# FFN with the activations as stationary operand: result by token, scale on VectorE, bias as a matmul, add on GpSimd

### What is the reference?

```python
h = W[x] + A[x] @ B
h = h + attention(layernorm(h))
# the feed-forward step:
alpha = mean(|w|, axis=1)                 # one scale per output feature
bw = where(w >= 0, 1, -1) * alpha
h = h + layernorm(h) @ bw.T + bias        # 512 -> 512
```

### What does the change do?

- FFN: `y2T_high` and `y2T_low` (128 features x 128 tokens) become stationary and the signs (512 columns) move, so the result is token by feature. Four-and-four matmuls for each of the two token halves, 16 a block, in place of 32.
- The bias, divided by the scale and split into a high and a low part, is added in the bank by one more matmul for each half, against a stationary operand that broadcasts one column.
- The scale is now a row over the features, the same on all partitions. It comes from an all-ones matmul over |w| in the set-up; VectorE multiplies each bank by it into `fa`, and GpSimd adds `fa` to `h`. In the last block VectorE adds too.
- The eight transposes of a block and ScalarE's scaling are gone, with their two bank fills.
- The second copy of the FFN weight is not loaded; the bias comes in, repeated on all partitions.
- Two gather tables, W|A for one half of a block and A|W for the other, with rows of 576 in place of 640 values.
- The cyclic order of all engines' steps is a new one.

```diff
-ROW = D + 2 * HALF
+ROW = D + HALF
...
+    ("dv_scan", 9, -45), ("pe_mus", 1, -12), ("act_rg", 0, -65), ("gp_kv", 1, -66), ("dv_mus", 9, -44),
...
-            sp.dma_start(wf, rows(w_ffn)).then_inc(w_f, 16)
+            sp.dma_start(bias_in, b_ffn).then_inc(w_fb, 16)
...
-                    nc.gpsimd.indirect_dma_start(h[:, q, c, :], None, tok, bass.IndirectOffsetOnAxis(ap=idx_u[:, b.off, c:c + 1], axis=0))\
+                    nc.gpsimd.indirect_dma_start(h[:, q, c * ROW:(c + 1) * ROW], None, (tok_wa, tok_aw)[c], bass.IndirectOffsetOnAxis(ap=idx_u[:, b.off, c:c + 1], axis=0))\
...
+            def add_ffn(t, c):
+
+                if last(t):
+                    return
+                emptied(pool, t, f"f{c}")
+                hc = rows_of(t.off % 4, c)
+                nc.gpsimd.tensor_tensor(hc, hc, fa[:, :], ALU.add).then_inc(p_h, 1)
...
-            def ffn_out(t, i):
-
-                if t.off > 0 and i == 0:
-                    filled(act, t + -1, "fT1")
-                w = filled(act, t, f"f{i}")
-                for g in range(2):
-                    o = 2 * i + g
-                    ins = nc.scalar.activation(fT[:, o, :], w[:, g * TB:g * TB + TB], ACT.Identity, scale=alpha[:, o:o + 1],
-                                               bias=vec_s[:, NC_FB + o:NC_FB + o + 1])
-                ins.then_inc(free[BANK[f"f{i}"]], 1)
...
-                dve.wait_ge(w_f, 32)
+                dve.wait_ge(w_f, 16)
                 nc.vector.tensor_scalar(wf_s[:, :, :], wf_t, 0.0, 0.5, ALU.is_ge, ALU.subtract).then_inc(c_f, 1)
-                nc.vector.tensor_reduce(alpha[:, :], wf, AX.X, ALU.add, apply_absolute_value=True).then_inc(c_f, 1)
-                dve.wait_ge(c_f, 2)
-                nc.vector.tensor_scalar(alpha[:, :], alpha[:, :], 2.0 / D, None, ALU.mult).then_inc(c_f, 1)
+                dve.wait_ge(c_f, 1)
+                nc.vector.tensor_tensor(wf_t, wf_t, wf_s[:, :, :].bitcast(F32), ALU.mult).then_inc(c_f, 1)
+
+            def ffn_rows():
+
+                dve.wait_ge(pe_alpha, 1)
+                dve.wait_ge(w_fb, 16)
+                dve.wait_ge(c_k, 1)
+                nc.vector.tensor_scalar(alpha[:, :], O[0][:, :], 4.0 / D, 1e-20, ALU.mult, ALU.max).then_inc(c_f, 1)
+                nc.vector.tensor_tensor(bias_col[:, :], ident[:, 0:1], ident[:, GLO:GLO + 1], ALU.add)\
+                    .then_inc(c_f, 1)
+                dve.wait_ge(c_f, 4)
+                nc.vector.reciprocal(inverse, alpha[:, :]).then_inc(c_f, 1)
...
-            def add_ffn(t, c):
-                hc, w = add_fill(t, f"fT{c}", c)
-                nc.vector.tensor_tensor(hc, hc, w[:, :], ALU.add).then_inc(free[BANK[f"fT{c}"]], 1)
+            def scale_ffn(t, c):
+
+                wait(dve, p_h, t.times(2, c))
+                w = filled(dve, t, f"f{c}")
+                nc.vector.tensor_tensor(fa[:, :], w[:, :], alpha[:, :], ALU.mult).then_inc(free[BANK[f"f{c}"]], 1)
+                if last(t):
+                    emptied(dve, t, f"f{c}")
+                    hc = rows_of(t.off % 4, c)
+                    nc.vector.tensor_tensor(hc, hc, fa[:, :], ALU.add).then_inc(p_h, 1)
...
             def scan(j, v):
+                if first(j) and v == 0:
+                    ffn_rows()
...
+            def sum_weight_sizes():
+
+                pe.wait_ge(c_one, 1)
+                pe.wait_ge(c_f, 2)
+                for k in range(KD):
+                    ins = nc.tensor.matmul(O[0][:, :], ones, wf_t[:, k, :], start=(k == 0), stop=(k == KD - 1))
+                ins.then_inc(pe_alpha, 1)
...
+                if n.off == 1:
+                    sum_weight_sizes()
...
                 w, f = fill(t, f"f{i}")
-                for g in range(2):
-                    o = 2 * i + g
-                    for k in range(KD):
-                        for y in (y2T_high, y2T_low):
-                            ins = nc.tensor.matmul(w[:, g * TB:g * TB + TB], wf_s[:, k, o * P:o * P + P],
-                                                   y[:, k, :, :].rearrange("p c t -> p (c t)"),
-                                                   start=(k == 0 and y is y2T_high), stop=(k == KD - 1 and y is y2T_low))
-                ins.then_inc(f, 1)
-
-            def turn_ffn(t, c):
-                emptied(pe, t, "f1")
-                w, f = fill(t, f"fT{c}")
-                for o in range(KD):
-                    ins = nc.tensor.transpose(w[:, o * P:o * P + P], fT[:, o, c * P:c * P + P], ident[:, :])
-                ins.then_inc(f, 1)
+                for k in range(KD):
+                    for y in (y2T_high, y2T_low):
+                        nc.tensor.matmul(w[:, :], y[:, k, i, :], wf_s[:, k, :], start=(k == 0 and y is y2T_high), stop=False)
+                nc.tensor.matmul(w[:, :], bias_col[:, 0:1].to_broadcast([P, P]), bias_s[:, :], start=False, stop=True).then_inc(f, 1)
```

More of the change, by code:

```diff
@@ new lines @@
+    ("sp_spread", 2, -23), ("pe_proj", 0, -12), ("dv_prod", 2, -45), ("act_zr", 1, -63), ("dv_scan", 10, -45),
+    ("gp_sq", 0, -67), ("pe_bs", 0, -13), ("act_c", 2, -64), ("dv_prod", 3, -45), ("sp_spread", 3, -23),
+    ("dv_prod", 4, -45), ("pe_agT", 0, -11), ("act_y", 0, -65), ("gp_gather", 0, -64), ("dv_scan", 11, -45),
+    ("pe_w2", 0, -12), ("dv_scan", 12, -45), ("sp_spread", 4, -23), ("act_t2", 0, -63), ("dv_yl", 0, -46),
+    ("gp_add", 0, -65), ("pe_lora", 0, -11), ("act_agT", 0, -62), ("dv_yl", 1, -46), ("pe_wo", 0, -14),
@@ new lines @@
+    ("dv_scan", 13, -45), ("sp_spread", 5, -23), ("gp_kv", 2, -66), ("act_bs", 0, -64), ("dv_prod", 5, -45),
+    ("pe_mus", 2, -12), ("dv_prod", 6, -45), ("act_ew", 0, -63), ("gp_gate", 0, -67), ("dv_out", 0, -46),
+    ("sp_spread", 6, -23), ("pe_wo", 1, -14), ("act_s1", 0, -62), ("dv_scan", 14, -45), ("pe_mus", 3, -12),
+    ("dv_out", 1, -46), ("gp_kv", 3, -66), ("act_c", 3, -64), ("dv_scan", 15, -45), ("sp_spread", 7, -23),
+    ("pe_proj", 1, -12), ("dv_prod", 7, -45), ("act_n1", 0, -62), ("gp_bonus", 0, -66), ("pe_mus", 4, -12),
@@ new lines @@
+    ("dv_zl", 0, -43), ("dv_gate", 0, -44), ("sp_spread", 8, -23), ("act_k", 0, -63), ("pe_xT", 0, -11), ("dv_ob", 0, -45),
+    ("gp_add", 1, -65), ("act_s2", 0, -65), ("dv_ob", 1, -45), ("pe_xT", 1, -11), ("dv_scan", 0, -44),
+    ("sp_spread", 9, -23), ("act_xT", 0, -62), ("gp_kv", 4, -66), ("pe_red", 0, -13), ("dv_scan", 1, -44),
+    ("dv_scan", 2, -44), ("act_n2", 0, -65), ("pe_pv", 0, -12), ("dv_gate", 1, -44), ("gp_add", 2, -65),
+    ("sp_spread", 10, -23), ("pe_pv", 1, -12), ("act_c", 0, -63), ("dv_mus", 0, -43), ("dv_mus", 1, -43), ("pe_yT", 0, -14),
@@ new lines @@
+    ("gp_kv", 5, -66), ("act_xT", 1, -62), ("dv_scan", 3, -44), ("sp_zg", 0, -22), ("pe_yT", 1, -14), ("dv_on", 0, -45),
+    ("act_v", 0, -63), ("gp_add", 3, -65), ("dv_prod", 0, -44), ("pe_pg", 0, -12), ("act_yT", 0, -65), ("dv_ruk", 0, -44),
+    ("sp_spread", 11, -23), ("dv_mus", 2, -43), ("pe_ffn", 0, -14), ("gp_kv", 6, -66), ("act_v", 1, -63),
+    ("dv_mus", 3, -43), ("pe_ffn", 1, -14), ("dv_agl", 0, -42), ("sp_spread", 12, -23), ("act_yT", 1, -65),
+    ("gp_add", 4, -65), ("dv_zg", 0, -43), ("pe_z", 0, -11), ("dv_scan", 4, -44), ("act_mx0", 0, -62), ("pe_red", 1, -13),
@@ new lines @@
+    ("dv_lora", 0, -42), ("sp_spread", 13, -23), ("gp_delta", 0, -64), ("act_th", 0, -63), ("dv_lora", 1, -42),
+    ("pe_red", 2, -13), ("dv_scan", 5, -44), ("act_z", 0, -62), ("gp_kv", 7, -66), ("dv_prod", 1, -44),
+    ("sp_spread", 14, -23), ("pe_red", 3, -13), ("dv_mus", 4, -43), ("act_c", 1, -63), ("pe_zr", 0, -11),
+    ("dv_mus", 5, -43), ("gp_mix0", 0, -64), ("act_store", 0, -65), ("dv_h2", 0, -45), ("sp_spread", 15, -23),
+    ("pe_pg", 1, -12), ("dv_scan", 6, -44), ("gp_h", 0, -67), ("act_d", 0, -63), ("pe_mus", 0, -11), ("dv_scan", 7, -44),
@@ L75 @@
+    ("dv_h2", 1, -45), ("sp_spread", 0, -22), ("act_sq", 0, -64), ("pe_var", 0, -13), ("gp_h", 1, -67), ("dv_mus", 6, -43),
+    ("act_zr", 0, -62), ("dv_mus", 7, -43), ("pe_zr", 1, -11), ("dv_scan", 8, -44), ("sp_spread", 1, -22),
+    ("gp_kv", 0, -65), ("act_th", 1, -63), ("pe_proj", 4, -12), ("dv_mus", 8, -43),
 ]
@@ L86 @@
     ("pe_yT", 0): ["yT0"], ("pe_yT", 1): ["yT1"], ("pe_ffn", 0): ["f0"], ("pe_ffn", 1): ["f1"],
-    ("pe_fT", 0): ["fT0"], ("pe_fT", 1): ["fT1"],
 }
@@ L148, in whole_run, with tower_kernel @@
                 pieces[what](Block(b), a)
-def tower_kernel(nc, x, tok, b_tok, vecs, wx1, wx2, wr, ww1, ww2, wk, wv, wg, wo, w_ffn, w_ffn_t, out):
+def tower_kernel(nc, x, tok_wa, tok_aw, b_tok, b_ffn, vecs, wx1, wx2, wr, ww1, ww2, wk, wv, wg, wo, w_ffn_t, out):
     ctx = ExitStack()
@@ L189, in tower_kernel @@
         gn_half = sb("gn_half", [P, 2 * VT])
-        alpha = sb("alpha", [P, KD])
+        alpha = sb("alpha", [P, D])
+        bias_s = sb("bias_s", [P, D], F32R)
+        bias_col = sb("bias_col", [P, 1], F32R)
         idx_u = sb("idx_u", [P, NBLK, TC], U32)
-        h = sb("h", [P, 4, TC, ROW])
+        h = sb("h", [P, 4, TC * ROW])
         agT = sb("agT_s", [P, P], F32R)
@@ L226, in tower_kernel @@
```

(87 more changed lines are left out.)

### What did one profiled run look like?

One profiled execution on the slowest core, in us unless ns is written; L12 is line 12 of the kernel. 1 busy time (PEld: TensorE's weight loads), 2 busy tenths in 40 slices (PEclk: granted clock), 3 DMA queues, 4 the chain that ended last, 5 costly groups with the idle time before them and its releaser, 6 DMA issues.

```text
span 1638.7 us, 28606 instructions
## 1 busy us (share of the span) xinstructions
PE 1595.7 (97%) x9834; PEld 1246.8 (76%) x9834; DVE 1504.7 (92%) x2366; ACT 1059.3 (65%) x2120; POOL 1350.9 (82%) x718
## 2 busy tenths in 40 slices
PE   6899999999999999999999999999999999999978
PEld 5777777877777787777788777778777777877756
DVE  4589999999999999999999999999999999999993
ACT  3347666776766676766667676667766666767544
POOL 4588888998888898888889888889888888988860
PEclk9999999999999999999999999999999999999999
DMA  8344465554456455446556445655544555544450
GB/s 275 72 90 78 107 134 121 113 119 92 108 118 134 113 122 102 98 105 132 122 114 131 92 100 112 134 118 116 108 99 104 126 128 111 130 98 96 95 115 26
DMA packets 169470, 184.52 MB, mean 113 GB/s; under 512 B 19440, under 2 KB 154224, under 8 KB 169200
## 3 DMA queue, kind: packets, MB, share of 16 engines
q1 hardware_dynamic: 155488, 144.95, 43.9%
q0 software_dynamic: 5120, 20.98, 4.8%
q10 hardware_dynamic: 8720, 16.78, 2.8%
HBM read 29.53 MB, written 16.78 MB: 28 GB/s over the span
## 4 chain that ended last, share of the span: by engine, by line
PE 86%; POOL 3%; DMA 3%; ACT 3%; DVE 3%; SPq 2%; issue 1%; DVEq 0%; POOLq 0%; ACTq 0%
PE W L966 33%; PE W L1170 13%; PE W L1185 7%; PE O L1130 7%; PE R L966 6%; PE W L1049 4%; PE W L1067 3%; PE W L973 3%; SPq L360 2%; PE W L1194 2%; POOL kv L433 2%; PE W L1118 2%; PE W L1110 1%; DMA state<-in_w_ffn 1%; DMA vB<-vT 1%
## 5 line engine op out<-in xcount | busy, mean ns | idle before, releaser
L892 DVE TENSOR_TENSOR_SCAN state<-DK,state,kv 128x256 f32<-128x256 f32 x1024 | 688.9, 730 | 19.4 <-POOL kv L433 18.0
L433 POOL TENSOR_TENSOR kv<-vB,kT 128x1024 f32<-128x1024 f32 x256 | 604.7, 2370 | 24.9 <-DMA vB<-vT 16.8
L422 POOL TENSOR_TENSOR mx<-mx,xT 128x1024 f32<-128x1024 f32 x160 | 349.6, 2185 | 157.0 <-DVE mx L862 156.7
L902 DVE TENSOR_TENSOR state<-state,R 128x1024 f32<-128x1024 f32 x256 | 303.8, 1207 | 22.3 <-PE R L966 21.3
L966 PE MATMUL W<-mx,wg_s 128*128 128x256 f32 x1024 | 231.4, 379 | 0.0
L966 PE MATMUL W<-mx,wv_s 128*128 128x256 f32 x1024 | 226.3, 379 | 0.3 <-ACT xT L505 0.3
L1170 PE MATMUL W<-wo_s,yT 128*128 128x512 f32 x496 | 226.3, 599 | 0.0
L862 DVE TENSOR_TENSOR mx<-W,delta 128x512 f32<-128x512 f32 x320 | 210.0, 681 | 10.6 <-PE W L1049 10.5
L966 PEld LDWEIGHTS W<-mx,wg_s 128*128 128x128 f32 x1024 | 194.4, 190 | 26.4
L966 PEld LDWEIGHTS W<-mx,wv_s 128*128 128x128 f32 x1024 | 192.2, 190 | 25.4 <-issue 0.5
L1170 PEld LDWEIGHTS W<-wo_s,yT 128*128 128x128 f32 x496 | 92.4, 196 | 95.2 <-issue 95.2
(11 more groups left out here) (130 smaller groups left out, 2976.8 us busy)
## 6 DMA issues: line engine op xcount, KB each, us to landing
vB<-vT SPq DMA_DIRECT2D x1024, 128.0 KB, 3.3
out_h<-h ACTq DMA_DIRECT2D x31, 512.0 KB, 5.0
zs<-zs SPq DMA_DIRECT2D x32, 64.0 KB, 1.9
state<-in_wx SPq DMA_DIRECT2D x1, 1280.0 KB, 7.8
h<-in_tok,idx_u POOLq DMA_INDIRECT x64, 6.0
wv_s<-in_wv SPq DMA_DIRECT2D x1, 1024.0 KB, 16.0
state<-in_w_ffn_t SPq DMA_DIRECT2D x1, 1024.0 KB, 18.5
state<-in_w_ffn SPq DMA_DIRECT2D x1, 1024.0 KB, 20.5
```

The source lines that it names most:

```text
L422: nc.gpsimd.tensor_tensor(m, m, xT[:, n.off % 2, :, 1:TB + 1], ALU.add).then_inc(p_add, 1)
L433: nc.gpsimd.tensor_tensor(kv[:, at:at + 2, :, :], vB[:, slot:slot + 2, :, :], kT[:, j.off % 2:j.off % 2 + 1, :, :].to_broadcast([P, 2, HH, ...
L892: ins = nc.vector.tensor_tensor_scan(state[:, v, hh, 1:TB + 1], d_t[:, hh, :], kv[:, v % KVRING, hh, :], state[:, v, hh, 0:1], ALU.mult, A ...
L902: nc.vector.tensor_tensor(s, s, R[:, :].rearrange("p (m a t) -> p m a t", m=1, a=HH).to_broadcast([P, 2, HH, TB]), ALU.mult)\
```

### How fast was the old version?

| | before |
|---|---|
| median of 3 runs | 1646.22 us (1641.84 to 1646.87) |
| profiled execution, its own time | 1641.28 us |
| its span | 1638.7 us |
| TensorE busy | 1595.7 us, 97% |
| VectorE busy | 1504.7 us, 92% |
| GpSimd busy | 1350.9 us, 82% |
| ScalarE busy | 1059.3 us, 65% |
| chain that ended last | TensorE 86%; GpSimd, DMA, ScalarE and VectorE 3% each |
| granted TensorE clock, mean | 0.996 |

### What was predicted before the run?

TensorE was taken to set the pace, at about 48.4 us a block. Saved transposes, 29 us, less a quarter lost in waits left 22; 2 us of set-up made 24 us less: 1622 us, range 1602 to 1639.

### Did it help?

Change in run time: +4.8%.

The changed kernel took 1724.02 us (median of 4 runs, 1722.34 to 1725.34) against 1644.22 us for the kernel before (median of 4 runs, 1641.84 to 1646.87), a ratio of 1.0484 [1.0462, 1.0507]: 80 us slower, where 24 us faster had been forecast.

A forecast was written before the change was run, and what follows sets the result against it.

The forecast's parts named there:

- That VectorE does as much as before, 46.5 us a block and 2 us behind TensorE: VectorE in the block loop: scaling replaces the add, so its work stays 46.5 us a block, 2 us behind TensorE.
- The 2 us to spare: VectorE in the steady stretch: its work was put only 2 us a block behind TensorE, which sets the pace.
- That the FFN matmuls come out even, the transposes are saved, and a quarter of the saving is lost in waits: TensorE's FFN: 18 matmuls take 3.9 us against 4.0; transposes save 29 us in 32 blocks, 22 after waits.
- That GpSimd stays under the block, at 44.7 us: GpSimd in the block loop: the add brings 2.5 us more, 44.7 in all, under a 47.5 us block.
- the forecast gain: Whole kernel: 24 us less, from 22 us in the blocks and 2 us in the set-up.
- That the set-up gets 2 us shorter: Set-up: it waits until 33.7 us for the second FFN weight, no longer loaded; this was given 2 us.
- The rival named: Block loop: FFN banks wait for VectorE, GpSimd delays keys times values, 1.3 us a block, about 1659 us; slower 0.10.

### Why was the prediction wrong?

**The main cause of the slower time is a wait inside one VectorE instruction that the change did not touch.** The split of the gate rank reads two tensors from SBUF. In the new order of steps it is issued just after GpSimd has begun a product of two SBUF tensors, and it does not finish before that product: 2.5 us instead of 0.48, in nearly every block. With its second tensor read from PSUM (the values are then wrong, and only the time is of use), and nothing else altered, it took 0.49 us at the same moment of the same GpSimd product, and the kernel took 1676.12 us instead of 1724.02: 48 of the 80 us. Moving the split alone in the kernel before, into a GpSimd add, made that kernel 42 us slower (1686.54 against 1644.90 us). The Trainium skill states the rule in "SBUF — State Buffer", section "Who interferes with whom": a VectorE instruction with two SBUF inputs contends with a GpSimd instruction that reads SBUF, since they share a read interface, while one with at most one SBUF input, outside the two-port performance modes, does not. The traces agree: 2.5 us with two, 0.49 us with one, and scans, which read the decay from PSUM, at 730 ns in both kernels.

**That VectorE does as much as before, 46.5 us a block and 2 us behind TensorE: this step failed.** The count of operations was right: the scaling takes 692 ns where the add took 680. But the sum took durations of the old order as fixed. VectorE's 579.52 us of 600, at 50.3 us a block, are 48.6 us of work a block, and 2.0 of the 2.1 us more are the split. The 2 us to spare seem not to have been spare either: with the split moved into a GpSimd add in the kernel before, it took 1.43 us more and the block 1.36 us more.

**That the FFN matmuls come out even, the transposes are saved, and a quarter of the saving is lost in waits: half right.** The transposes went, 0.93 us a block. The 18 wide matmuls took 4.38 us and not 3.9: about 0.23 us each and 0.42 for the first, where two LoRA matmuls over half the rows had suggested 0.215. The saving was 0.57 us a block, 18 us in all, and not 29. None of it reached the time: with the collision taken away the block still took 48.80 us against 48.33 before. The largest piece found is at the head means: from their start to the next on TensorE it is 1.10 us in place of 0.43, of which 0.42 us wait for the bank that VectorE's gate product frees, and that wait stays with the collision taken away (5.5 us in 600). How the rest is shared out was not isolated.

**That GpSimd stays under the block, at 44.7 us: the size was right, the use of it was not.** An add took 1285 ns (1271 forecast). That a sum of busy times fits into a block does not say that the operations fit between their neighbours: with the new FFN in the old order, GpSimd ran with gaps of at most 0.5 us from one wait of up to 4 us to the next and held 60% of the chain that ended last, VectorE waited 1.8 us a block for it, and the kernel took 1704.01 us, though the split took only 0.485 us there. So the old order would not have given the forecast gain, at least as it was fitted here.

**That the set-up gets 2 us shorter: this failed.** The signs were made at 32.16 us instead of 33.68, but the product that gives the sizes of the weights took 4.14 us where the reduction had taken 2.27. Both of its tensors lie in SBUF, it was issued at 33.41 us, and GpSimd was in an add until 35.40 us, so the same wait would fit; that was not isolated. Then 6.9 us of rows stood in front of the first scan, 3.35 us of them one reciprocal. Making these rows earlier brought the second block forward by 5.2 us. In all the first block cost 14.4 us and the end 9 us more. With the new FFN in the old order they cost only 5.8 and 2.4 us more, so the larger part of both seems to come with the new order of steps. At the end TensorE's clock has a part: after TensorE had waited 6.84 and then 1.99 us, the FFN matmuls started about 0.43 us apart until 1683.9 us and 0.23 us apart after that. The granted clock was 0.85 in the last 64 us, against 0.95 in the kernel before, so for some of that time it was at the lower of its two levels, 1.2 GHz. What the clock cost in all was not isolated.

**The rival named** (bank waits of 1.3 us a block and GpSimd holding back keys times values, 1659 us) had the right sign and not the cause. TensorE did wait 14.4 us in 600 us for VectorE, 1.2 us a block, but with the second tensor in PSUM 5.7 us of it were left; and in that stretch of the changed kernel VectorE never waited for keys times values.

In sum, of 80 us: 48 by the split, about 5 by the rows in front of the first scan (from the trace), and some 27 shown by place only (the rest of the first block, the end, and the waits that ate TensorE's saving). These 27 us keep an open cause.

### What carries over to other kernels?

Before a change of order, list the VectorE operations with both inputs in SBUF, and look at what GpSimd does at that moment: such an operation belongs where GpSimd is waiting, best right ahead of the VectorE operation that it waits for, or one of its inputs belongs in PSUM. An instruction whose duration differs between two profiles at the same shape can hold a hidden wait, which no idle column shows. When two or three engines stand above 90%, a sum of busy times is a lower bound of the block and not a forecast: follow the chain through each engine's order.

### What did the runs show of the hardware that was not expected?

- A VectorE instruction that waits for GpSimd shows the wait as its own duration: the split of the gate rank took 2464 ns on average instead of 484, with 0.4 us idle before all twelve in the stretch.
- VectorE, once waiting, came in between two GpSimd operations that follow each other: with the split put one place earlier in the changed kernel, it ended at 1033.73 us, and the GpSimd product listed from 1033.40 us took 2.55 us instead of 2.37.
- A VectorE reciprocal of 128x512 elements took 3.35 us, a product of the same size 0.70 us.
